# Two transformer-like layers on one NeuronCore: another order of the same stages and another choice of PSUM banks

**Profiler page.** How to read it: one execution, slowest core, us unless ns; L and a number is a source line. 1 busy time by engine, 2 the same in 40 slices (tenths; PEclk the granted TensorE clock), 3 DMA queues, 4 the chain that set the end, 5 groups by cost and what they waited for, 6 DMA issues and landing times.

```text
span 694.5 us, 14791 instructions
## 1 busy us (share of the span) xinstructions
PE 546.2 (79%) x5863; PEld 366.2 (53%) x5863; DVE 499.4 (72%) x1469; ACT 264.1 (38%) x550; POOL 104.5 (15%) x75
## 2 busy tenths in 40 slices
PE   4962576278978867897998978999868688997687
PEld 3751353125766654583466856762357566632453
DVE  2699999994278999998258594499969994411661
ACT  2664010054565110228753411466721111266233
POOL 6165000000265000005520000470000000000000
PEclk9995676579999895699899987998988878999899
DMA  7341333000313330003016210000145300000000
GB/s 251 106 128 34 139 123 123 1 4 3 122 50 81 123 124 1 4 2 123 1 54 200 78 47 1 1 3 17 51 164 176 123 2 2 0 19 1 1 1 15
DMA packets 15158, 43.40 MB, mean 62 GB/s; under 512 B 3631, under 2 KB 10927, under 8 KB 11986
## 3 DMA queue, kind: packets, MB, share of 16 engines
q1 hardware_dynamic: 14694, 42.26, 18.0%
q10 hardware_dynamic: 396, 0.20, 0.1%
HBM read 39.11 MB, written 3.15 MB: 61 GB/s over the span
## 4 chain that ended last, share of the span: by engine, by line
PE 42%; DVE 42%; issue 10%; ACT 4%; DMA 1%; POOL 1%; SPq 0%; ACTq 0%; DVEq 0%
PE experts L738 8%; DVE nmax L1397 6%; PE outs L904 4%; DVE scaled L1373 4%; PE turn L658 4%; PE turn L867 3%; DVE high_hot L1362 3%; PE turn L883 3%; PE turn L704 2%; DVE z L1341 2%; DVE topi L1261 2%; DVE picks L1339 2%; PE turn L836 2%; DVE nwide L1406 2%; PE turn L728 2%
## 5 line engine op out<-in xcount | busy, mean ns | idle before, releaser
L1168 ACT ACTIVATE probs<-turn 128x512 f32<-128x512 f32 x176 | 97.3, 599 | 54.9 <-PE turn L867 21.4
L1397 DVE TENSOR_REDUCE nmax<-turn 128x2 f32<-128x512 f32 x128 | 87.5, 686 | 41.1 <-PE turn L816 40.1
L613 POOL TENSOR_TENSOR left<-left,dots 128x512 f32<-128x512 f32 x32 | 45.8, 1439 | 344.3 <-ACT dots L1051 344.2
L816 PE MATMUL turn<-stackk,stackq 125*128 125x256 bf16 x256 | 57.6, 325 | 35.3 <-DVE nmax L1397 20.0
L738 PE MATMUL experts<-shared,dots 128*128 128x256 f32 x256 | 59.2, 391 | 0.0
L728 PE MATMUL turn<-scaled,high_hot 128*128 128x32 bf16 x1536 | 44.9, 181 | 16.7 <-issue 7.3
L717 PE MATMUL turn<-dots,shared 128*128 128x32 bf16 x1536 | 44.5, 180 | 16.9 <-DVE shared L1323 8.8
L728 PEld LDWEIGHTS turn<-scaled,high_hot 128*128 128x128 bf16 x1536 | 43.6, 100 | 23.7 <-issue 18.4
L717 PEld LDWEIGHTS turn<-dots,shared 128*128 128x128 bf16 x1536 | 43.3, 99 | 24.1 <-DVE shared L1323 13.2
L1061 ACT ACTIVATE dots<-turn 128x512 f32<-128x512 f32 x32 | 18.8, 595 | 94.5 <-PE turn L728 94.3
L738 PEld LDWEIGHTS experts<-shared,dots 128*128 128x128 f32 x256 | 50.4, 199 | 7.4
(11 more groups left out here) (180 smaller groups left out, 939.6 us busy)
## 6 DMA issues: line engine op xcount, KB each, us to landing
shared<-scratchh SPq DMA_DIRECT2D x16, 1024.0 KB, 4.9
shared<-w_up_table SPq DMA_DIRECT2D x4, 2048.0 KB, 7.8
stackq<-scratchq SPq DMA_DIRECT2D x12, 384.0 KB
scratchq<-parts SPq DMA_DIRECT2D x4, 384.0 KB, 2.6
stackk<-scratchk SPq DMA_DIRECT2D x12, 96.0 KB
xnext<-x SPq DMA_DIRECT2D x4, 256.0 KB, 2.7
wup<-w_wup SPq DMA_DIRECT2D x1, 1024.0 KB, 5.1
xres<-x SPq DMA_DIRECT2D x4, 256.0 KB, 4.8
```

Source lines behind the costliest of these rows:

```text
L816: ins = mm(ps[:, t * S:(t + 1) * S], stackq[r, m, t * P:(t + 1) * P], stackk[r, m // QUAD, :], start=True, stop=True)
L1168: fn(probs[:, at % PROBS, :], ps[:, :], ACT.Exp).then_inc(exp_done[layer], 1)
L1397: v.tensor_reduce(nmax[:, :, m], ps[:, :].rearrange("p (t k) -> p t k", k=S), AX.X, ALU.max, negate=True)\
```

**Timings so far.**

- median of three runs: 700.35 us (697.94 to 701.03)
- span of the profiled execution: 694.5 us
- PE busy: 546.2 us (79%)
- DVE busy: 499.4 us (72%)
- ACT busy: 264.1 us (38%)
- POOL busy: 104.5 us (15%)
- read from memory by DMA: 39.11 MB
- shares of the chain that ended last: PE 42%, DVE 42%, waiting for no visible cause ("issue") 10%, ACT 4%

**Computes.**

```python
xn = layernorm(x)
s = attention0(xn)        # 32 heads of width 8, 8 key groups, softmax over 256 keys
g = silu(experts(xn))     # see below
x = x + s * g
xn = layernorm(x)
s = attention1(xn)        # 16 heads of width 16, 4 key groups, causal, a linear position bias
g = silu(int8_linear(xn)) # rows quantised to int8, 256 x 256 weights
x = x + s * g

def experts(h):           # 2048 experts
    h = silu(h @ W_up.T + b_up) @ W_down.T + b_down        # 256 -> 1024 -> 128
    sx, sy = top_8 of (h @ W_q.T) against two sets of 45 keys, for each of 8 heads
    sc, pk = top_8 of all 64 sums sx + sy                  # 8 experts for each head
    z = silu((h . down_embed[expert]) * softmax(sc))
    return sum over heads and picks of z * up_embed[expert]
```

**Modification.** No function and no instruction is changed. The five strings hold the same calls (607 of the PE, 410 of ACT, 436 of the DVE, 64 of POOL, 51 of SP) in another order, and most PE calls write other banks. The diff replaces the strings. Cut into the stretches between the first `max0`, `nm0` and `over0` (PE: `ctx0`) of each batch, these calls change their stretch:

| stretch | PE: goes / comes | DVE: goes / comes |
|---|---|---|
| start to max0:0 | (`fold` behind `up:0.3`) | / topl:0.1 |
| max0:0 to nm0:0 | 4 spread:0 / table:1.0 | topl:0.1, 3 onehot:0, 6 scale:0 / a topi:1 (topv:1.0 stands earlier) |
| nm0:0 to over0:0 | turnw:1 / 4 spread:0, norm0:2, 3 table:1 | topi:1, match:1, 2 onehot:1, lowhot:1 / 6 scale:0, 3 onehot:0 |
| over0:0 to max0:1 | 4 table:1, norm0:2, down:2 / turnw:1, 2 pick:1 | / 2 onehot:1, lowhot:1, match:1, 3 pick:1, norm1:0 |
| max0:1 to nm0:1 | 2 pick:1, 5 max1:0, 4 spread:1, nm1:0 / down:2, table:2.0 | norm1:0, 3 pick:1, 5 scale:1, 8 max1:0, 4 onehot:1 / |
| nm0:1 to over0:1 | nm1:0, 2 table:2, turnw:2, 3 sc1:0 / 4 spread:1, 4 max1:0 | 2 lift1:0, nm1:0, lowhot:2, 2 onehot:2, 2 match:2 / 5 scale:1, 4 onehot:1, 6 max1:0 |
| over0:1 to max0:2 | an up:3 / max1:0, 2 nm1:0, turnw:2, table:2, 3 sc1:0, 2 pick:2, spread:2 | hs:3 / 2 lift1:0, 2 max1:0, 3 onehot:2, lowhot:2, nm1:0, 2 match:2, 2 pick:2, weigh:2, scale:2 |
| max0:2 to nm0:2 | 2 pick:2, spread:2, 6 table:3 / up:3, nm1:1, sim:3, sc1:1 (both mix:2 stand later) | 2 pick:2, weigh:2, onehot:2, scale:2 / hs:3, nm1:1, topv:3.0 |
| nm0:2 to over0:2 | nm1:1, sim:3, sc1:1, qkv0:3 / 5 table:3 | nm1:1, topv:3.0, 2 onehot:3 / |
| over0:2 to max0:3 | / qkv0:3, table:3, 2 qkv1:2, max1:2 | / onehot:3, weigh:3, zs:3, 2 max1:2 |
| max0:3 to nm0:3 | 2 qkv1:2, max1:2, 7 spread:3, 2 mix:3 / 2 sc1:2, 3 pv1:2 | weigh:3, zs:3, 7 scale:3, 2 max1:2, 6 onehot:3 / |
| nm0:3 to over0:3 | 2 sc1:2, 3 pv1:2 / 7 spread:3 | / 7 onehot:3, 7 scale:3 |
| over0:3 to the end | / 2 mix:3 | |

ACT and POOL follow with the copies of these calls. The diff, cut to the lines that the steps of the prediction speak of:

```diff
 PE_PLAN = """
-    norm0:0.0/0 up:0.0/1 up:0.1/2 up:0.2/3 fold:0.0/45 up:0.3/0 down:0.0/1 sim:0.0/23 table:0.0/4 sim:0.1/50 qkv0:0.0/12
...
-    max0:0.27/1 max0:0.28/2 max0:0.29/5 max0:0.30/4 spread:0.2/0 max0:0.31/3 spread:0.3/0 nm0:0.0/1 sc0:0.0/0 sc0:0.1/2
-    sc0:0.2/5 sc0:0.3/4 pv0:0.0 sc0:0.4/3 spread:0.4/1 sc0:0.5/0 pv0:0.1 sc0:0.6/2 sc0:0.7/5 pv0:0.2 sc0:0.8/4 sc0:0.9/3 pv0:0.3
...
-    nm1:1.0/3 max0:2.15/4 spread:2.6/1 max0:2.16/0 spread:2.7/5 max0:2.17/2 sc1:1.0/43 max0:2.18/1 mix:2.0 max0:2.19/0 mix:2.1
...
-    max0:3.4/2 pick:3.5/3 max0:3.5/0 pick:3.6/1 max0:3.6/4 pick:3.7/2 max0:3.7/5 quant:2.0/0 max0:3.8/3 spread:3.0/1 max0:3.9/4
-    spread:3.1/2 max0:3.10/0 max1:2.1/53 max0:3.11/1 max1:2.2/42 max0:3.12/0 max1:2.3/51 max0:3.13/3 spread:3.2/4 max0:3.14/0
...
-    spread:3.6/2 max0:3.20/5 nm1:2.0/1 max0:3.21/3 spread:3.7/4 max0:3.22/0 sc1:2.0/25 max0:3.23/1 mix:3.0 max0:3.24/3 mix:3.1
...
-    pv0:3.15 ctx0:3.0/41 flip0:3.0/2 proj0:3.0/5 norm1:3.0/3 qkv1:3.0/0 qkv1:3.1/4 turnq:3.0/1 max1:3.0/25 quant:3.0/3
...
+    norm0:0.0/0 up:0.0/1 up:0.1/2 up:0.2/3 up:0.3/4 fold:0.0/50 down:0.0/1 sim:0.0/23 table:0.0/4 sim:0.1/50 qkv0:0.0/12
...
+    sim:1.1/10 max0:0.7/5 pick:0.0/3 max0:0.8/1 table:1.0/0 pick:0.1/2 pick:0.2/3 max0:0.9/4 max0:0.10/5 max0:0.11/2 max0:0.12/1
...
+    max0:0.28/2 max0:0.29/3 max0:0.30/5 max0:0.31/4 nm0:0.0/1 sc0:0.0/2 sc0:0.1/3 sc0:0.2/5 sc0:0.3/4 sc0:0.4/1 pv0:0.0
+    sc0:0.5/2 spread:0.0/3 pv0:0.1 sc0:0.6/5 sc0:0.7/4 pv0:0.2 sc0:0.8/1 sc0:0.9/2 sc0:0.10/5 pv0:0.3 spread:0.1/4 sc0:0.11/3
...
+    max0:1.26/1 max0:1.27/0 max0:1.28/5 max0:1.29/4 max0:1.30/3 qkv1:0.2/1 max0:1.31/0 table:2.0/5 spread:1.0/4 nm0:1.0/3
...
+    ctx1:0.1/0 max0:2.24/1 max0:2.25/2 max0:2.26/4 max0:2.27/5 mix:2.0 max0:2.28/3 nm1:1.1/1 max0:2.29/2 flip1:0.0/0 max0:2.30/4
+    table:3.0/5 max0:2.31/3 mix:2.1 sc1:1.2/24 nm0:2.0/0 proj1:0.0/3 sc1:1.3/12 pv1:1.2 sc1:1.4/45 pv1:1.3 sc1:1.5/01 sc0:2.0/2
...
+    max0:3.31/5 nm0:3.0/3 ctx1:2.1/0 sc0:3.0/2 sc0:3.1/1 sc0:3.2/5 sc0:3.3/3 sc0:3.4/2 pv0:3.0 sc0:3.5/1 sc0:3.6/5 pv0:3.1
...
+    sc0:3.14/2 pv0:3.5 sc0:3.15/5 spread:3.2/0 sc0:3.16/3 pv0:3.6 sc0:3.17/1 sc0:3.18/2 pv0:3.7 sc0:3.19/5 spread:3.3/4
...
+    pv0:3.15 spread:3.7/2 ctx0:3.0/53 mix:3.0 flip0:3.0/1 mix:3.1 proj0:3.0/0 norm1:3.0/4 qkv1:3.0/2 qkv1:3.1/5 max1:3.0/31
...
 DVE_PLAN = """
-    norm0:0.0 hs:0.0 hs:0.1 hs:0.2 hs:0.3 norm0:1.0 topv:0.0 topi:0.0 topp:0.0 split0:0.0 topw:0.0 topl:0.0 topv:0.1 hs:1.0
-    topi:0.1 hs:1.1 topp:0.1 hs:1.2 topw:0.1 max0:0.0 topl:0.1 max0:0.1 places:0.0 max0:0.2 hs:1.3 max0:0.3 norm0:2.0 max0:0.4
...
-    max0:1.0 norm1:0.0 max0:1.1 pick:1.0 max0:1.2 round1:0.0 max0:1.3 pick:1.1 max0:1.4 pick:1.2 max0:1.5 pick:1.3 max0:1.6
...
-    over1:2.0 max0:3.31 nm0:3.0 over1:2.1 fin1:2.0 over0:3.0 over0:3.1 res0:3.0 norm1:3.0 res0:3.1 round1:3.0 norm1:3.1 max1:3.0
...
+    norm0:0.0 hs:0.0 hs:0.1 hs:0.2 hs:0.3 norm0:1.0 topv:0.0 topi:0.0 topp:0.0 topv:0.1 split0:0.0 topi:0.1 topw:0.0 topl:0.0
+    topp:0.1 hs:1.0 topw:0.1 hs:1.1 topl:0.1 hs:1.2 max0:0.0 places:0.0 max0:0.1 hs:1.3 max0:0.2 lowhot:0.0 max0:0.3 onehot:0.0
+    max0:0.4 match:0.0 topv:1.0 max0:0.5 pick:0.0 topi:1.0 max0:0.6 norm0:2.0 match:0.1 max0:0.7 pick:0.1 max0:0.8 match:0.2
...
+    scale:0.0 topl:1.0 onehot:0.1 scale:0.1 onehot:0.2 topp:1.1 scale:0.2 onehot:0.3 scale:0.3 onehot:0.4 scale:0.4 onehot:0.5
+    scale:0.5 onehot:0.6 scale:0.6 onehot:0.7 scale:0.7 topw:1.1 topl:1.1 places:1.0 over0:0.0 split0:1.0 over0:0.1 onehot:1.0
...
+    norm1:0.0 pick:1.2 max0:1.0 max0:1.1 match:1.2 max0:1.2 pick:1.3 max0:1.3 round1:0.0 max0:1.4 weigh:1.0 max0:1.5 pick:1.4
...
+    topv:3.0 max0:2.28 max0:2.29 max0:2.30 max0:2.31 nm0:2.0 topi:3.0 lift1:1.1 topp:3.0 topv:3.1 topl:3.0 topw:3.0 fin1:0.0
...
+    out1:2.0 max0:3.25 max0:3.26 max0:3.27 scale:3.0 max0:3.28 max0:3.29 over1:2.0 max0:3.30 max0:3.31 nm0:3.0 onehot:3.1
...
+    scale:3.7 onehot:3.7 fin1:2.0 over0:3.0 over0:3.1 res0:3.0 norm1:3.0 res0:3.1 round1:3.0 norm1:3.1 max1:3.0 out1:3.0
...
 SP_PLAN = """
-    x:0.0 weights:0.0 res:0.0 x:1.0 weights:0.1 weights:0.2 weights:0.3 ones:0.0 x:2.0 weights:0.4 store0:0.0 stack0:0.0
-    high:0.0 same:0.0 x:3.0 same:0.1 same:0.2 same:0.3 table:0.0 high:1.0 same:1.0 same:1.1 store0:1.0 stack0:1.0 res:1.0
-    same:1.2 same:1.3 table:1.0 high:2.0 same:2.0 same:2.1 res:2.0 same:2.2 store0:2.0 same:2.3 stack0:2.0 table:2.0 out:0.0
-    high:3.0 out:1.0 same:3.0 same:3.1 store0:3.0 stack0:3.0 res:3.0 same:3.2 same:3.3 table:3.0 out:2.0 out:3.0 out:3.1
+    x:0.0 weights:0.0 weights:0.1 x:1.0 weights:0.2 weights:0.3 store0:0.0 stack0:0.0 x:2.0 high:0.0 same:0.0 same:0.1 same:0.2
+    same:0.3 ones:0.0 res:0.0 table:0.0 weights:0.4 x:3.0 high:1.0 same:1.0 store0:1.0 same:1.1 stack0:1.0 same:1.2 same:1.3
+    table:1.0 res:1.0 high:2.0 same:2.0 same:2.1 same:2.2 store0:2.0 same:2.3 stack0:2.0 table:2.0 out:0.0 high:3.0 same:3.0
+    same:3.1 res:2.0 store0:3.0 stack0:3.0 same:3.2 same:3.3 table:3.0 res:3.0 out:1.0 out:2.0 out:3.0 out:3.1
```

More of the change, by code:

```diff
@@ new lines @@
+    table:1.5/3 ctx0:0.0/51 turnw:1.0/4 up:2.0/2 table:1.6/5 flip0:0.0/0 up:2.1/4 proj0:0.0/1 table:1.7/2 up:2.2/3 up:2.3/0
+    pick:1.0/4 pick:1.1/5 max0:1.0/1 pick:1.2/2 max0:1.1/3 pick:1.3/0 norm1:0.0/4 max0:1.2/5 max0:1.3/2 max0:1.4/1 down:2.0/3
+    max0:1.5/5 max0:1.6/0 pick:1.4/2 max0:1.7/1 max0:1.8/5 pick:1.5/3 max0:1.9/2 max0:1.10/0 max0:1.11/1 pick:1.6/5 max0:1.12/3
+    max0:1.13/2 sim:2.0/05 max0:1.14/1 turnq:0.0/0 max0:1.15/5 qkv1:0.0/4 max0:1.16/3 max0:1.17/2 pick:1.7/1 qkv1:0.1/5
@@ L152 @@
-    sc1:0.3 firsts:2.6 firsts:2.7 seconds:2.6 sc1:0.4 sc1:0.5 seconds:2.7 flip0:1.0 proj0:1.0 sc1:0.6 ev1:0.0 sc1:0.7 gate:1.1
-    qkv0:2.0 sc1:0.8 sc1:0.9 norm1:1.0 sc1:0.10 sc1:0.11 tanh:2.0 ev1:0.1 norm0:3.0 qkv1:1.0 up:3.0 qkv1:1.1 up:3.1 qkv1:1.2
-    up:3.2 up:3.3 down:3.0 tanh:2.1 spread:2.0 spread:2.1 spread:2.2 flip1:0.0 spread:2.3 spread:2.4 spread:2.5 spread:2.6
-    spread:2.7 sc1:1.0 sc1:1.1 mixed:2.0 gate:2.0 firsts:3.0 firsts:3.1 seconds:3.0 sc1:1.2 seconds:3.1 sc1:1.3 firsts:3.2
@@ L165 @@
[L165 to L168 removed]
+    norm0:0.0 init:0.0 up:0.0 up:0.1 up:0.2 up:0.3 fold:0.0 down:0.0 sim:0.0 firsts:0.0 init:0.1 sim:0.1 seconds:0.0 firsts:0.1
@@ new lines @@
+    spread:0.7 sc0:0.24 sc0:0.25 sc0:0.26 sc0:0.27 firsts:1.0 sc0:0.28 mixed:0.0 sc0:0.29 seconds:1.0 sc0:0.30 firsts:1.1
+    firsts:1.2 sc0:0.31 seconds:1.1 qkv0:1.0 seconds:1.2 ev0:0.1 firsts:1.3 norm0:2.0 firsts:1.4 seconds:1.3 turnw:1.0 up:2.0
+    firsts:1.5 flip0:0.0 seconds:1.4 up:2.1 seconds:1.5 firsts:1.6 proj0:0.0 gate:0.0 firsts:1.7 seconds:1.6 up:2.2 seconds:1.7
+    gate:0.1 up:2.3 down:2.0 tanh:1.0 sim:2.0 norm1:0.0 qkv1:0.0 turnq:0.0 tanh:1.1 qkv1:0.1 sim:2.1 quant:0.0 nm0:1.0
+    spread:1.0 spread:1.1 sc0:1.0 sc0:1.1 sc0:1.2 sc0:1.3 sc0:1.4 sc0:1.5 sc0:1.6 sc0:1.7 qkv1:0.2 spread:1.2 sc0:1.8 sc0:1.9
@@ new lines @@
+    lowhot:1.0 match:1.0 hs:2.0 match:1.1 res0:0.0 hs:2.1 onehot:1.1 hs:2.2 res0:0.1 hs:2.3 pick:1.0 pick:1.1 norm0:3.0
+    norm1:0.0 pick:1.2 max0:1.0 max0:1.1 match:1.2 max0:1.2 pick:1.3 max0:1.3 round1:0.0 max0:1.4 weigh:1.0 max0:1.5 pick:1.4
+    max0:1.6 match:1.3 max0:1.7 zs:1.0 max0:1.8 pick:1.5 max0:1.9 max0:1.10 pick:1.6 max0:1.11 max0:1.12 topv:2.0 max0:1.13
+    topi:2.0 max0:1.14 max0:1.15 scale:1.0 max0:1.16 pick:1.7 max0:1.17 max0:1.18 weigh:1.1 max0:1.19 zs:1.1 max0:1.20 max0:1.21
@@ new lines @@
+    max0:1.22 max0:1.23 max0:1.24 max0:1.25 max0:1.26 max0:1.27 max0:1.28 max0:1.29 max0:1.30 max0:1.31 nm0:1.0 scale:1.1
+    onehot:1.2 scale:1.2 topp:2.0 scale:1.3 onehot:1.3 scale:1.4 onehot:1.4 scale:1.5 onehot:1.5 scale:1.6 onehot:1.6 onehot:1.7
+    scale:1.7 topw:2.0 topv:2.1 topi:2.1 out1:0.0 topl:2.0 max1:0.0 max1:0.1 topp:2.1 max1:0.2 max1:0.3 max1:0.4 topl:2.1
+    max1:0.5 topw:2.1 max1:0.6 max1:0.7 places:2.0 max1:0.8 max1:0.9 over0:1.0 over0:1.1 lift1:0.0 max1:0.10 onehot:2.0
+    max1:0.11 lowhot:2.0 nm1:0.0 onehot:2.1 res0:1.0 match:2.0 match:2.1 lift1:0.1 res0:1.1 pick:2.0 norm1:1.0 pick:2.1
```

203 lines of the change are left out of this document (91 added, 112 removed).

**Predicted.** No engine bounds the whole: DVE or PE leads by stretch, partly taking turns. The stretch terms sum to -32; 694.5 - 32 + 5.9 (median above profiled span) = 668 us, range 645 to 703.

**Effect.** Change in run time: -5.9%.

The changed kernel takes 658.5 us (655.2 to 662.4) against 700.05 us of the kernel before in the same rounds: ratio 0.9413, with an interval of 0.9367 to 0.9459. The forecast was 668, so the sign and the size were right, and the gain is 41.5 us where 32 were forecast. The profiled span is 653.2 us against 694.5. That execution itself took 655.2 us, 2.0 above its span; the other 3.3 us up to the median are spread between executions.

What follows compares the result with a forecast made beforehand.

Steps and rivals of the forecast that it cites:

- a B into a C: A B holds a batch's 32 row-maxima calls, a C its scores and values; DVE work so moved was to cost nothing.
- A with B0: From the start to batch 0's first store of maxima: -7 us (-11 to -2).
- B1 and B3: Row maxima of batches 1 and 3: -20 us (-24 to -12) and -32 us (-36 to -24).
- E: From batch 3's first division to the end, with both mix:3 calls added: +13 us (+10 to +16).
- D1: From batch 1's first division to batch 2's first row maximum: +10 us (+5 to +14).
- C0 and C1: Scores and values of batches 0 and 1: 0 us (-4 to +8) each.
- B2: Batch 2's row maxima: -11 us (-16 to -3), -5 for PE calls leaving, -6 of 15 waited behind mix calls.
- C2: Scores and values of batch 2: 0 us (-3 to +6), with +4 taken for contention with GpSimd.
- D0: From batch 0's first division to batch 1's first row maximum: +6 us (0 to +9).
- Rival one, handshakes: Spreads among the scores wait for their two-buffered tiles: +22 us, 690 (683 to 699), chance 0.20.
- Rival two, the clock in the C's: PE clock falls to 0.66 in the scores of batches 0, 1 and 3: +50 us, 718, chance 0.17.
- C3: Scores and values of batch 3, with spreads added on the PE: +5 us (+1 to +10).

Runs made afterwards that it cites:

- thin_tiles: The changed kernel with one-hot and scaled tiles written for only 1 of 16 tokens from the third use on: 660.1 us in one run.
- b0_back: The changed kernel with batch 0's first four spreads and their scale and one-hot calls put back among its row maxima: 661.6 us.
- pool_writes1: The changed kernel with batch 1's third bf16 table parts set to zero by GpSimd, the subtraction before for 8 of 128 tokens: 652.7 us in one run.
- prep1_back: The changed kernel with batch 1's turned weights, low_hot, first two one-hots and first match put back among batch 0's scores: 655.7 us.
- b3_back: The changed kernel with batch 3's eight spreads, their one-hots and scales and both mix calls put back among its row maxima: 684.3 us.
- second profile: The changed kernel profiled once more without any edit: 657.0 us, ratio 0.9409.
- fill_pause: The changed kernel with 12 matmuls without use on the PE in its pause behind proj0 of batch 3: 655.6 us.
- best2: The changed kernel with the edits of prep1_back and fill_pause, split0:1.0, layer norms, same:1.1 and match:1.1 earlier, and matmuls without use in more PE pauses: 647.7 us.

**Why the prediction was right, and where it was not.**

- The base, "DVE work shifted from a B into a C costs nothing as long as the C's PE has room", held. The term of A with B0 and those of B1 and B3 came within 2 us, and the signs that the prediction named came too: waits of the DVE of 1.6 and 2.9 us in B1 and B3, E at 67, D1 at 48, C0 and C1 within 1 us of before. What the rows and runs show of it: without any tile work (thin_tiles) the C's keep their length, and b0_back prices four spreads at 8.1 us in B against 4.4 in C. So the tiles are free in a C, the PE's matmuls are not. C0 came to its 0 as a sum of these 4.4 and of 4.3 that the rest of it gained, which the prediction didn't have and no run explains. The wait of `topv:1.0`, taken at 2.5, was 0.44. The terms of B1, D1 and D2 have no run of their own: they agree in size only.
- B2 was mis-sized: -22.0 for -11, and both parts of the term were. One is "-6 of those 15", which let the end of the maxima keep most of the waits behind the mix calls. In the kernel before these waits are 7.75 and 6.44 (the prediction took 7.75 twice), in the kernel after 2.27. Its second mix call starts 0.9 us ahead of the cut and runs beside C2, which grew by 1.9 only. With both calls put back the stretch is 9.5 longer, so their place alone is worth 9.5, not 6. The other part is "-5" for the PE calls that left, where 12.5 remain. By the DVE, the 22.0 are 3.1 of busy time and 18.9 of idle time (24.6 to 5.7), of which 11.9 stood behind the mix calls; the other 7.0 stood between the maxima, 2.71 of it ahead of `mix:2.0` and some 4 among the tables behind `mix:2.1`. The clock may have a share in this. In B2 of the kernel before:

```profile
404.35:428.24 23.89, 19.10 (x292) 13.21 (x293) 19.39 (x36) 4.64 (x8) 0.00 (x0) 0.65 0.01 2
...
425.72 8.43 PE L738 MATMUL experts<-shared,dots 128*128 128x256 f32 x32
...
441.54 0.69 DVE L1397 TENSOR_REDUCE nmax<-turn 128x2 f32<-128x512 f32 x1 [6.44 <-PE turn L816]
```

  and the second mix call of the kernel after:

```profile
424.12 7.07 PE L738 MATMUL experts<-shared,dots 128*128 128x256 f32 x32
```

  In the first row the PE runs at 0.65; in the kernel after the whole stretch has 1.00. I read the 0.88 of rows 1 as one figure for the stretch and gave the clock no term there. But from 398.6 to 423.2 the DVE works without a wait over 0.3 us, so a faster PE would have gained hardly anything up to there. The 2.71 ahead of `mix:2.0` and the 8.43 of this call against 7.07 are what is left for the clock: some us at the most, argued from the rows, no run isolates it.
- D0 was mis-sized: +11.6 for +6. The steps that failed are the price of the calls that came, with "less 1 for overlapping ends", and the use of all the free time. The DVE's busy time rose by 16.4, not 13.5, and 2.6 us of idle were left instead of none. A part of the first is the GpSimd: the three instructions of `split0:1.0` take 5.04 us now where they took 2.47 in D0 of the kernel before. The middle one, before and after:

```profile
199.22 0.56 DVE L1382 CAST parts<-hot 128x768 bf16<-128x768 f32 x1
```

```profile
190.76 1.66 DVE L1382 CAST parts<-hot 128x768 bf16<-128x768 f32 x1
```

  In the kernel before the GpSimd stands idle at that time, from 197.2 to 200.3; in the kernel after it subtracts. The prediction put the contention of rows 7 into C2 (there the DVE's busy time rose by 0.4, although by the prediction calls of some 4 us left it, so the contention came) and forgot it in D0. The 8.2 of pool_writes1 are not this error: the GpSimd was as busy in D0 before (16.40 against 15.57), and some of its cost was there already. prep1_back adds that 5.6 us of moved calls are worth only 1.6, as a wait for a DMA stands next.
- E came to +10.2 in the first profile and +11.2 in the second; the mechanism is as told (the mix calls between `ctx0:3` and `proj0:3`), and b3_back, where they are gone from E, gives 11.4 back. That its clock can fall behind the pause was not foreseen.
- Rival one, handshakes, has fallen (thin_tiles; PE idle ahead of the spreads 0.6 us). Rival two, the clock in the C's, did not come: 0.92 and 0.97 in C0 and C1 against 0.91 and 0.86, and only C3 fell, from 1.00 to 0.87, which may hold the 2 us by which it exceeds its term (in the second profile it has 0.91 and exceeds it by 0.8). A low clock does cost time, but behind pauses, in E above all, and some us. The Trainium skill, page "TensorE: Matmul & The Clock Gate", section "Part 1: The HAM clock gate", has throttled as the default and activity as the release; fill_pause and best2, with 0.96 to 1.00 where matmuls without use fill a pause, agree.
- The 658.5 us are inside the range of 645 to 703. Of the terms' errors D0's +5.6 and B2's -11 make most of the 9.5 by which the forecast was too high; that they cancel in part is luck. Luck too is that "5.9 above it, which stays" fitted: executions of the kernel after lie only 1.8 to 2.0 above their own spans, and the rest is by how much the profiled one was faster than the median.

**What to carry to other kernels.**

Count the work of each engine by stretch, not over the span: where two engines alternate through a few banks, work of both can add up instead of overlapping. Here 27 us of PE and 15 of DVE work made B3 38 us longer, while C3 and E, which they left, became only 17.6 shorter. A long matmul group is best put where the engine that reads the banks has other work, not in the middle of a chain of evictions (9.5 us for two such groups in B2). When calls are moved, price them by rows from the place where they go, with the neighbours that they will have there.

**What was not expected of the hardware.**

After the same pause of the PE, 5.16 us, the granted clock was 0.64 for the next 8 us in one profile and 0.50 for 17 us in another, with the same calls and a PE busy for 15.4 of these 17 us. Twelve matmuls without use in the pause kept the stretch at 0.96 to 1.00. And a residual instruction of 0.42 us takes 1.40 to 1.49 beside GpSimd subtractions, about 3.4 times as long, where rows 7 have 2.19 for 1.23. A cast, with one input only, went from 0.56 to 1.66 beside them.
